# Convolution taps split in the small code book and fetched as bf16, instead of split after the fetch

### Which function is being tuned?

```python
def attention(x):                                # x: (16, 256, 32, 32) fp32
    p = einsum('oc,bchw->bohw', W_qkv, x) + b_qkv
    ph = p.reshape(b, 8, 32, 1024)               # q = k = v = ph
    att = softmax(einsum('bhdn,bhen->bhde', ph, ph) * 1024 ** -0.5)
    out = einsum('bhde,bhen->bhdn', att, ph).reshape(b, c, h, w)
    return einsum('oc,bchw->bohw', W_proj, out) + b_proj[None, :, None, None]

def depthwise(x):                                # 7x7, padding 3, one filter for each channel
    idx = (ch * 1337 + kh * 7919 + kw * 2971 + 3 * 104729) % 2048
    signs = +-1 by the parity of (ch * 4099 + kh * 6151 + kw * 14887 + const)
    weight = codebook[idx] * signs               # codebook: 2048 fp32 numbers
    return conv(x, weight, groups=256) + bias[None, :, None, None]

x = x + attention(group_norm(x))                 # 32 groups
return x + depthwise(group_norm(x))
```

### What was edited?

The book is spread fourteen times over a DRAM tensor as it is, and eight DMAs of 256 single elements each read it back permuted into 128 x 16. GpSimd changes the signs and splits these 2,048 numbers into three bf16 parts (`cut_book`) between `power(0)` and `power(1)`; three DMAs store the parts nine times over, and twelve DMAs fetch the taps as bf16 straight into `taps`. `tap_part` and `tap_rest` are gone. `taps` is now slot by channel, so the band's kinds lie in the order tap row, channel, and the copies out of PSUM read with a stride of 16 elements.

```diff
-        taps = sb("taps", [PARTS * TAPS, C, SLOTS], BF16)
+        taps = sb("taps", [PARTS * TAPS, SLOTS, C], BF16)
...
-                src = SPREAD[f][:, u * CB * SLOTS:(u + 1) * CB * SLOTS].rearrange("p (k r) -> p k r", r=ROWS)
+                src = SPREAD[f][:, u * CB * SLOTS:(u + 1) * CB * SLOTS].rearrange("p (t r c) -> p t c r", r=ROWS, c=CB)
                 for wo in range(2 * f + u, W, NEAR):
-                    yield band[:, par, :, wo * ROWS:(wo + 1) * ROWS], src, edge[:, wo:wo + 1]
+                    dst = band[:, par, :, wo * ROWS:(wo + 1) * ROWS].rearrange("p (t c) r -> p t c r", c=CB)
+                    yield dst, src, edge[:, wo:wo + 1]
...
-            sp.dma_start(perm, perm_d).then_inc(perm_loaded, 16)
+            sp.dma_start(book_turns, book.rearrange("n o -> o n").to_broadcast([PERM_COPIES, BOOK])).then_inc(book_turned, 16)
...
             load(1, 1)
             load(2, 2)
 
-            sp.wait_ge(book_signed, 1)
-            sp.dma_start(book_wide.rearrange("(k p j) -> p k j", k=COPIES, p=P),
-                         book_sb.unsqueeze(1).to_broadcast([P, COPIES, BOOK // P])).then_inc(book_stored, 16)
...
+            sp.wait_ge(book_turned, 16)
+            for turn in range(P // PERM_ROWS):
+                sp.dma_start(book_sb[PERM_ROWS * turn:PERM_ROWS * (turn + 1), :],
+                             bass.AP(book_turns.tensor, PERM_START + PERM_TURN * turn,
+                                     [[PERM_ROW, PERM_ROWS], [PERM_COL, BOOK // P]]), allow_slow_non_contiguous=True)\
+                  .then_inc(book_gathered, 16)
...
+            load_later(3, 0)
+            sp.wait_ge(book_cut, 1)
+            for q in range(PARTS):
+                sp.dma_start(book_wide[q, :].rearrange("(k p j) -> p k j", k=COPIES, p=P),
+                             book_parts[:, q, :].unsqueeze(1).to_broadcast([P, COPIES, BOOK // P])).then_inc(book_stored, 16)
+            load_later(4, 1)
+            sp.wait_ge(book_stored, PARTS * 16)
+            sp.wait_ge(taps_zeroed, 1)
+            for q in range(PARTS):
+                for r in range(ROWS):
...
+                    sp.dma_start(taps[q * TAPS + r * KS:q * TAPS + (r + 1) * KS, r + 1:r + 1 + KS, :], src)\
+                      .then_inc(taps_gathered, 16)
+            load_later(5, 2)
...
-            def tap_rest(q, piece):
...
+            def cut_book():
+
+                pool.wait_ge(book_gathered, P // PERM_ROWS * 16)
+                pool.tensor_scalar(book_sb[:, TAP_0 % 2::2], book_sb[:, TAP_0 % 2::2], -1.0, None, ALU.mult).then_inc(book_link, 1)
+                pool.wait_ge(book_link, 1)
+                pool.tensor_copy(book_parts[:, 0, :], book_sb).then_inc(book_link, 1)
+                pool.wait_ge(book_link, 2)
+                pool.tensor_tensor(book_rest, book_sb, book_parts[:, 0, :], ALU.subtract).then_inc(book_link, 1)
...
             power(0)
-            pool.wait_ge(consts_loaded, N_CONST * 16)
-            pool.wait_ge(perm_loaded, 16)
-            for j in range(BOOK // P):
-                if j == GATHERS_FIRST:
-                    power(1)
-                pool.indirect_dma_start(book_sb[:, j:j + 1], None, book,
-                                        bass.IndirectOffsetOnAxis(ap=perm[:, j:j + 1], axis=0))\
-                    .then_inc(book_gathered, 16)
...
+            cut_book()
+            power(1)
             power(2)
             square(0, first=True)
-            pieces = [(q, piece) for q in range(PARTS - 1) for piece in range(TAP_PIECES)]
-            for i in range(3, 3 + len(pieces)):
-                power(i)
-                tap_rest(*pieces[i - 3])
-                square(i - 2)
-            with pool.Fori(3 + len(pieces), B) as i:
+            with pool.Fori(3, B) as i:
                 power(i)
                 square(i - 2)
...
-            def tap_part(q):
...
-                if only(i, 1, 1 + TAP_PIECES):
-                    tap_part((i - 1) // TAP_PIECES)
+                if only(i, 3):
+                    act.wait_ge(book_stored, PARTS * 16)
...
-                                   taps[:, bass.ds(k * CB, CB), :].rearrange("p c e -> p (c e)"), start=True, stop=True)
+                                   taps[:, :, bass.ds(k * CB, CB)], start=True, stop=True)
...
-                    T.matmul(dst[:, c, :, :], band[:, par, ch * KINDS + 1, :], src, start=True, stop=False)
+                    T.matmul(dst[:, c, :, :], band[:, par, CB + ch, :], src, start=True, stop=False)
```

More of the change, by code:

```diff
@@ L31 @@
 BF16, F16 = mybir.dt.bfloat16, mybir.dt.float16
-U16, U32 = mybir.dt.uint16, mybir.dt.uint32
+U16 = mybir.dt.uint16
 BF16_ONE = 0x3F80
@@ L56 @@
 TAP_0 = HASH_0 * _INV % BOOK
-GATHERS_FIRST = 5
 COPIES = 9
@@ L62 @@
 PARTS = 3
-TAP_PIECES = 2
 TAPS = 32
+PERM_ROW, PERM_COL = HASH_C * 16 % BOOK, HASH_C % BOOK - BOOK
+PERM_TURN, PERM_START, PERM_COPIES = HASH_C * 256 % BOOK, 6 * BOOK, 14
+PERM_ROWS = 16
 CB = 16
@@ L83, in shape_constants @@
     mask = np.where(head[:, None] == head[None, :], 0.0, -1e30).astype(np.float32)
-    perm = (HASH_C * np.arange(BOOK) % BOOK).astype(np.uint32).reshape(P, BOOK // P)
     spread = np.zeros((PARTS, TAPS, NEAR, W, ROWS), np.uint16)
@@ L94, in shape_constants @@
     return {
-        "ident": ident, "mask": mask, "perm": perm,
+        "ident": ident, "mask": mask,
         "spread": spread.reshape(PARTS * TAPS, NEAR * P), "edge": edge.reshape(P, W),
@@ L115, in end, with build @@
         assert self.n == self.links, (self.n, self.links)
-def build(nc, x, wqT, wq, wpT, bq, bp, cbias, book, ident_d, mask_d, perm_d, spread_d, edge_d, out):
+def build(nc, x, wqT, wq, wpT, bq, bp, cbias, book, ident_d, mask_d, spread_d, edge_d, out):
     ctx = ExitStack()
@@ L194, in build @@
         smax, nmax, ssum, srec, aw = (column() for _ in range(5))
-        K_T = PARTS * TAPS
-        gathered = slab(B // 2, SLOTS * C)[0:K_T, :].rearrange("p (e c) -> p e c", e=SLOTS)
         wrest = [halves(slab(B // 2 + 2, 2 * CH * C)[:, i * CH * C:(i + 1) * CH * C]) for i in range(2)]
-        perm, book_sb = slab(B // 2 + 3, 32)[:, 0:BOOK // P].bitcast(U32), slab(B // 2 + 3, 64)[:, 32:32 + BOOK // P]
-        book_wide = nc.dram_tensor("book_wide", (COPIES * BOOK,), F32, kind="Internal").ap()
+        book_sb, book_rest = (slab(B // 2 + 3, 96)[:, i * 32:i * 32 + BOOK // P] for i in range(2))
+        book_parts = slab(B // 2 + 3, 96)[:, 64:88].bitcast(BF16).rearrange("p (q j) -> p q j", q=PARTS)
+        book_wide = nc.dram_tensor("book_wide", (PARTS, COPIES * BOOK), BF16, kind="Internal").ap()
+        book_turns = nc.dram_tensor("book_turns", (PERM_COPIES, BOOK), F32, kind="Internal").ap()
         shift_rows = nc.dram_tensor("shift_rows", (C, B), F32, kind="Internal").ap()
@@ L238, in build @@
         first_loaded = [sem(f"first{h}_loaded") for h in range(CH)]
-        perm_loaded, book_gathered, book_signed = sem("perm_loaded"), sem("book_gathered"), sem("book_signed")
-        book_stored, room_zeroed, taps_gathered = sem("book_stored"), sem("room_zeroed"), sem("taps_gathered")
-        part_ready, spread_loaded = sem("part_ready"), sem("spread_loaded")
+        book_turned, book_gathered, book_link = sem("book_turned"), sem("book_gathered"), sem("book_link")
+        book_cut, book_stored = sem("book_cut"), sem("book_stored")
+        taps_zeroed, taps_gathered, spread_loaded = sem("taps_zeroed"), sem("taps_gathered"), sem("spread_loaded")
         fixed_ready, wq_link, wq_ready = sem("fixed_ready"), sem("wq_link"), sem("wq_ready")
@@ L255, in build @@
         x1_out = sem("x1_out")
-        fold_link, rest_ready, last_squared = sem("fold_link"), sem("rest_ready"), sem("last_squared")
+        fold_link, last_squared = sem("fold_link"), sem("last_squared")
         squared, sq_ready, sq_summed = sem("squared"), sem("sq_ready"), sem("sq_summed")
@@ L330, in load_later @@
                 load(i, turn)
-            with sp.Fori(0, (B - 4) // 3) as it:
+            load_later(3, 0)
[8 more added lines that the diff above has]
+                for r in range(ROWS):
+                    src = bass.AP(book_wide.tensor, q * COPIES * BOOK + TAP_START + (KS - 1) * TAP_H,
+                                  [[TAP_W, KS], [-TAP_H, KS], [1, C]])
+                    sp.dma_start(taps[q * TAPS + r * KS:q * TAPS + (r + 1) * KS, r + 1:r + 1 + KS, :], src)\
+                      .then_inc(taps_gathered, 16)
+            load_later(5, 2)
+            with sp.Fori(1, (B - 4) // 3) as it:
                 for u in range(3):
@@ L390, in _ @@
             pool.memset(back[:, :, :], 0.0).then_inc(fixed_ready, 1)
-            pool.memset(gathered, 0.0).then_inc(room_zeroed, 1)
+            pool.memset(taps[:, :, :], 0.0).then_inc(taps_zeroed, 1)
             def power(i):
@@ L411, in square @@
                 fold(i, (squared, i + 1))
-            def tap_rest(q, piece):
[L415 to L418, removed]
+            def cut_book():
[5 more added lines that the diff above has]
```

(35 more changed lines are left out.)

### What does the profiler show before the change?

The page is one execution under the profiler, slowest core; times in us unless marked ns, Lnnn a source line. Parts: engine busy times, 40 slices in busy tenths (PEclk is TensorE's granted clock), DMA queues, the critical chain, the costliest instruction groups (busy, mean ns, idle before and its releaser), DMA issues.

```text
span 564.3 us, 10793 instructions
## 1 busy us (share of the span) xinstructions
PE 505.6 (90%) x3486; PEld 441.8 (78%) x3486; DVE 446.9 (79%) x1134; ACT 352.1 (62%) x843; POOL 243.1 (43%) x125
## 2 busy tenths in 40 slices
PE   3899299837969999999999999779999999999995
PEld 3578187626757788888888887679999999999995
DVE  5887389748968877788778854959999998898985
ACT  2458863965255466645665463457888888888870
POOL 4374157524942654356434653532335225243320
PEclk9999799869979999999999999889999999999998
DMA  7107120202020122202200000011633633437335
GB/s 246 46 1 200 71 77 0 75 0 75 1 75 16 60 74 74 57 17 74 74 0 2 1 0 15 20 39 38 181 102 102 202 96 110 116 94 197 98 102 149
DMA packets 48921, 42.05 MB, mean 75 GB/s; under 512 B 8276, under 2 KB 42656, under 8 KB 48896
## 3 DMA queue, kind: packets, MB, share of 16 engines
q1 hardware_dynamic: 48384, 41.72, 25.3%
q0 software_dynamic: 512, 0.01, 0.1%
HBM read 24.82 MB, written 16.90 MB: 74 GB/s over the span
## 4 chain that ended last, share of the span: by engine, by line
PE 70%; DVE 13%; issue 5%; ACT 5%; POOL 3%; DMA 2%; SPq 1%; DVEq 0%; POOLq 0%; ACTq 0%
PE bank L956 13%; PE bank L1061 11%; PE bank L1063 10%; PE bank L1062 9%; PE bank L939 6%; PE bank L1024 5%; PE bank L888 4%; PE bank L991 3%; DVE back L625 3%; ACT taps L498 2%; PE bank L1015 2%; PE bank L901 2%; DVE bn L649 2%; PE bank L1001 2%; POOL yT L427 2%
## 5 line engine op out<-in xcount | busy, mean ns | idle before, releaser
L505 ACT ACTIVATE band<-bank,edge 128x192 f32<-128x192 f32 x488 | 154.1, 531 | 40.2 <-PE bank L1063 31.3
L460 POOL TENSOR_TENSOR yT<-yT,soft_room 128x2048 f32 (+3 forms) x18 | 68.2, 3794 | 109.3 <-DMA soft_room<-shift_rows 108.5
L1061 PE MATMUL bank<-yT,band 128*128 (+1 forms) x512 | 105.8, 289 | 3.4 <-POOL yT L460 3.4
L1063 PE MATMUL bank<-yT,band 128*128 (+1 forms) x512 | 100.4, 278 | 0.0
L410 POOL TENSOR_TENSOR band<-yT 128x2048 f32 (+1 forms) x14 | 50.6, 3614 | 112.5 <-ACT yT L518 112.5
L1062 PE MATMUL bank<-yT,band 128*128 (+1 forms) x512 | 97.2, 272 | 0.0
L956 PE MATMUL bank<-nt_room,band 128*128 128x256 f32 x352 | 88.4, 392 | 0.5 <-ACT yT L518 0.5
L1061 PEld LDWEIGHTS bank<-yT,band 128*128 128x128 f32 x512 | 78.9, 195 | 5.1 <-issue 3.6
L1062 PEld LDWEIGHTS bank<-yT,band 128*128 128x128 f32 x512 | 79.4, 196 | 0.0
L1063 PEld LDWEIGHTS bank<-yT,band 128*128 128x128 f32 x512 | 79.3, 195 | 0.0
L862 DVE TENSOR_TENSOR yT<-yT,weights 128x512 f32 x64 | 77.1, 1205 | 0.0
(11 more groups left out here) (114 smaller groups left out, 825.5 us busy)
## 6 DMA issues: line engine op xcount, KB each, us to landing
out<-yT SPq DMA_DIRECT2D x15, 1024.0 KB, 5.9
yT<-in_x SPq DMA_DIRECT2D x10, 1024.0 KB, 5.5
band<-in_x SPq DMA_DIRECT2D x5, 1024.0 KB, 5.5
weights<-table_rows SPq DMA_DIRECT2D x16, 256.0 KB, 3.4
soft_room<-shift_rows SPq DMA_DIRECT2D x16, 128.0 KB, 5.9
band<-in_x SPq DMA_DIRECT2D x2, 512.0 KB, 4.6
out<-yT SPq DMA_DIRECT2D x2, 512.0 KB, 3.8
yT<-book_wide SPq DMA_DIRECT2D x12, 49.0 KB
```

The lines of the kernel that those rows point to most:

```text
L460: return pool.tensor_tensor(own, own, shifts[:, u, chans, images].rearrange("p c b -> p b c").unsqueeze(3) .to_broadcast([P, images.stop - ...
L505: ins = nc.scalar.activation(dst, src, ACT.Copy, scale=keep)
L1061: T.matmul(dst[:, c, :, :], band[:, par, ch * KINDS + 1, :], src, start=True, stop=False)
L1063: ins = T.matmul(dst[:, c, :, 0:HG - 1], band[:, par, ch * KINDS, :], src[:, :, 1:HG], start=False, stop=True)
```

### What were the times without the change?

| | |
|---|---|
| time, median of 3 | 563.95 us |
| the profiled execution, its own time | 566.07 us, span 564.3 us |
| busy, share of the span | TensorE 90%, VectorE 79%, ScalarE 62%, GpSimd 43% |
| DMA share, 0 to 20 us, 20 to 40 us, 40 to 60 us | 0.64, 0.02, 0.64 |
| TensorE busy of 20 us, from 60, 100, 140, 180, 200 us | 10.75, 12.13, 14.65, 20.00, 20.00 us |
| the whole chain, largest shares | PE 70%, DVE 13%, issue 5%, ACT 5%, POOL 3%, DMA 2% |
| line 498 (`tap_part`), 2 instructions | 13.84 us each (median), starting at 52.8 and 106.1 us |
| ScalarE's copy of 512 contiguous fp32 of PSUM (L491) | mean 595 ns |
| VectorE line 625 in the chain up to 215 us | 4.10, 4.19 and 7.10 us |

### What was expected?

TensorE bounds the convolution, left alone; the attention half loses time on late images before image 7. 563.95 - 43 (long operations removed) + 4 (wait for the permuted book) = 525 us, 8 times in 10 within 518 to 536.

### Faster or slower?

New time over old: 0.9289, so faster.

The kernel after takes 525.42 us (median of 4 runs, 523.59 to 525.85); in the same comparison the kernel before took 564.62 us. The ratio is 0.9289, with a 95% interval of 0.9257 to 0.9321: 7.1% faster.

The account below looks back on a forecast made before the run.

Parts of the forecast that it names:

- Which stretch the gain would come from: Attention half, images before image 7: late before; after image 1, six images follow at 18.23 us each, all on the path.
- The size of that gain: Images 2 to 7 at the full rate: 52 + 6 x 18.23 = 161 us against 205, a gain of 43 us.
- The delay by the new DMAs: GpSimd waits for the permuted book, raising image 1's power at 28 us, not 24.73: about 4 us for every later image.
- The slower kernel that the prediction feared: Single-float pieces cost 50 us in all, GpSimd holds image 1 until 75 us: about 571 us; chance of slower 0.03.
- The strided copies out of PSUM: Band copies, 154.1 us in total, read with a stride at near contiguous cost (646 against 595 ns); little is lost.

### Why was the prediction right, and which of its terms were not?

**The main cause.** Six long operations have left the queues of ScalarE and GpSimd. Before, ScalarE converted the fetched taps from fp32 to bf16 in two operations of 3,072 columns, 13.84 us each, and GpSimd took the remainders in four subtractions of 1,536 columns, 4.3, 4.2, 7.2 and 7.2 us. They were that long because `taps` was channel by slot, so that the 2-byte elements which they wrote or read there lay 24 bytes apart. With nothing changed but the order of `taps`, and what follows from it, the conversions took 2.76 us and the subtractions 3.09, and the time fell to 531.07 us: some 34 of the 39 to 40 us. Moving the split into the small book takes both away altogether and brings the other 5 to 6 us (525.42 us). The moved split with the old order wasn't run, so how much it would bring by itself is open. Plain DMAs in place of the gather brought nothing (524.14 us with the gather put back).

**Where the long operations hurt.** In two places of about the same size. ScalarE works in order, and with the two old conversions put back on data that nobody reads, the kernel took 545.72 us. VectorE stood still under the subtractions: with these alone put back, again on data that nobody reads, its operation on 32 columns took 4.18, 4.19, 7.16 and 7.12 us in place of 0.18, and the kernel 548.35 us. The two costs, 20.3 and 22.9 us, add up to more than the 39 to 40 of the change. In steps 2 and 4, where both occur (a step runs from one image's last TensorE product to the next's, step 2 from image 1's to image 2's), the kernel before lost 28.1 us against the kernel after, and the two runs together lose 33.6: side by side, the two delays hide a part of each other.

**Which stretch the gain would come from: right, but for one step.** The prediction said that the images before image 7 are late, that the pipeline would run at 18.23 us a step from image 1 on, and that this is all on the path. Steps 3 to 7 now take 18.23 or 18.24 us, step 2 takes 19.88; image 7's last product starts 40.7 us earlier, and the span is 40.6 us shorter.

**The size of that gain: 43 us forecast, 41.0 measured.** From image 1's last product to image 7's the time fell from 152.1 to 111.1 us. The prediction took 161 us from 205 and called it 43, where it is 44. It started the full rate at 52 us, when ScalarE was done with image 1, but TensorE's last product of that image ended at 53.05 us. And it gave step 2 the full rate, while one small VectorE addition there, at line 732, now takes 2.31 us: it starts 0.06 us behind a GpSimd operation that sums squares and takes 2.36 us, and ends with it.

**The delay by the new DMAs: 4 us forecast, at most 0.3 measured.** This step failed. The prediction let the 2,048 single floats queue behind the image loads, guessed 8 us for them from there, and had GpSimd late for image 1's power, at about 28 us in place of 24.73 (which is 3.3 us, entered as 4). But the eight DMAs were issued from 8.05 to 17.5 us, beside the loads, and the split ran from 19.94 to 21.57 us. GpSimd then waited 3.50 us for VectorE's variance and raised the power at 25.06 us. Even the 0.3 us is not clear of the scatter: with the same DMAs in place, the run with the conversions put back had this power at 24.58 us. The eight DMAs took 9.46 us to issue, and each landed 4.4 to 8.1 us after its issue; all of it lies in time in which GpSimd had nothing else to do. The slower kernel that the prediction feared, with 50 us for these pieces, didn't come about either: from the first issue to the start of the split passed 11.9 us.

The errors of the two terms, 2.0 and 3.7 us, work against each other in the sum, and the profiled execution from which the 43 us were read was 2.1 us longer than the median from which they were taken; that 525 came out beside a measured 525.42 us owes something to luck.

**The strided copies out of PSUM: right.** The band's copies took 531 ns before and after, and 154.1 us in all.

**What the prediction left out.** It put the gain down to work taken away, which is so, but didn't ask why a copy of 3,072 columns takes 13.84 us, and so missed that a change of order alone brings most of the gain. The trace before had the comparison, in ScalarE's timeline, 74 to 82 us:

```profile
76.88 2.37 ACT L485 ACTIVATE band<-band,columns_room 128x1024 f32<-128x1024 f32 x2 [1.08 <-DVE columns_room L669]
```

These two operations on 1,024 contiguous columns took about 1.2 us each, which is a quarter of the time per column.

**Why the old order was dear, and why VectorE stood still.** In order, the conversion takes 2.76 us. The Trainium skill, page "ScalarE: Activation LUTs", section "What ACT_TABLE_LOAD costs", gives 186 ns and 0.833 ns per column for an activation with immediate scale and bias; for 3,072 columns that makes 2.75 us, an estimate from that page. The contiguous conversion agrees with it; for the strided one the measurement, 13.84 us, decides against it. The Trainium skill, page "SBUF — State Buffer", section "Door 1: The DMA port swizzle", says that each access that crosses to a new 16-byte line pays a penalty; by that rule elements 24 bytes apart pay it every time, and the fall from 13.84 to 2.76 us by the order alone agrees. That the dear part is the stride is shown; that it is this penalty, no run here separates.

VectorE's operation on 32 columns started 0.06 us behind GpSimd's first subtraction, in the run with the subtractions put back, and ended with it: 62.48 + 4.18 and 62.42 + 4.20 us. The Trainium skill, page "SBUF — State Buffer", section "Who interferes with whom", says that VectorE and GpSimd share a pair of ports, that a VectorE `tensor_scalar` in a mode with two ports needs it, and that whoever comes second is blocked for the whole instruction. The matching ends agree; whether line 625 runs in that mode no run here shows, and a form of it that leaves the shared ports alone wasn't tried.

### What carries over to other kernels?

Hold the time of an operation against the time per column of another on the same engine before planning to remove it: the copy here took five times as long as it does in order (13.84 and 2.76 us), and turning the destination's order round got most of the gain. An operation off the critical path can still hold the engine next to it; look for small operations that end together with a long one of GpSimd. And before a new wait is priced, see what the waiting engine would wait for in any case: here GpSimd still had 3.5 us of slack when the new work was done.

### What did the runs show of the hardware that was not expected?

- ScalarE wrote 3,072 bf16 columns in 13.84 us at a stride of 24 bytes and in 2.76 us in order; 96 or 64 partitions made no difference (13.86 and 13.86 us with the conversions put back, 2.77 and 2.76 in order).
- GpSimd's subtraction of 1,536 columns took 3.09 us in order, 4.2 to 4.3 us with one bf16 input read at that stride, and 7.1 to 7.2 us with the bf16 output at it as well.
- Eight DMAs of 256 single floats each took SyncE 9.46 us to issue, 0.45 to 2.68 us each, where the loads of a whole image took about 0.5 us each (two in 0.98 us).
- With the subtractions put back, the two waits of VectorE of 7.1 to 7.2 us cost 8.4 and 9.0 us, as TensorE, out of work for 5.62 and 5.43 us, came back at a lower granted clock (mean 0.84 of 100 to 120 us and 0.83 of 140 to 160 us, part of it at 1.2 GHz in place of 2.4). The waits of 4.2 us cost 2.8 and 2.6 us, at a clock of 1.00.
